# Moving every SBUF tensor of an attention block to 32 modulo 64 bytes

**Profile.** The page is one execution under the profiler, slowest core; times in us unless marked ns, Lnnn a source line. Parts: engine busy times, 40 slices in busy tenths (PEclk is TensorE's granted clock), DMA queues, the critical chain, the costliest instruction groups (busy, mean ns, idle before and its releaser), DMA issues.

```text
span 246.7 us, 3571 instructions; the slowest of 8 cores (245.6 to 246.7 us)
## 1 busy us (share of the span) xinstructions
PE 237.3 (96%) x1152; PEld 197.1 (80%) x1152; DVE 178.2 (72%) x252; ACT 131.5 (53%) x174; POOL 11.6 (5%) x13
## 2 busy tenths in 40 slices
PE   7888999899999999999999999999999999999995
PEld 7756898677888888888888888888888888888785
DVE  2489788899786885979787975979556855678231
ACT  2052659987566626674466626674565556654100
POOL 0000006800000000000000000000000000000000
PEclk9999999999999999999999999999999999999999
DMA  5920015676655229761675329261674357447741
GB/s 113 301 97 1 3 20 151 133 223 157 137 122 89 81 44 233 233 144 30 135 193 88 100 31 237 74 125 48 128 210 65 113 118 206 73 120 175 189 180 47
DMA packets 16929, 30.63 MB, mean 124 GB/s; under 512 B 1680, under 2 KB 3984, under 8 KB 16912
## 3 DMA queue, kind: packets, MB, share of 16 engines
q1 hardware_dynamic: 16768, 30.41, 50.1%
q10 hardware_dynamic: 144, 0.00, 0.0%
HBM read 9.44 MB, written 4.19 MB: 55 GB/s over the span
## 4 chain that ended last, share of the span: by engine, by line
PE 76%; DVE 7%; issue 7%; ACT 5%; DMA 3%; SPq 0%; DVEq 0%; POOL 0%; ACTq 0%; POOLq 0%
PE ps_scores L599 11%; PE ps_scores L600 11%; PE ps_scores L601 11%; PE ps_out L601 10%; PE ps_out L599 10%; PE ps_out L600 10%; PE ps_task L601 4%; PE ps_task L600 4%; PE ps_task L599 4%; DMA x_sb<-x 3%; ACT probs L392 2%; DVE bn L441 1%; DVE neg_max L490 1%; ACT pT_hi L361 1%; ACT probs L399 1%
## 5 line engine op out<-in xcount | busy, mean ns | idle before, releaser
L392 ACT ACTIVATE probs<-ps_scores,neg_max 128x1024 f32<-128x1024 f32 x32 | 35.7, 1115 | 48.4 <-DVE neg_max L490 48.4
L490 DVE TENSOR_REDUCE neg_max<-ps_scores 128x1 f32<-128x1024 f32 x32 | 39.1, 1221 | 29.7 <-PE ps_scores L601 29.7
L599 PE MATMUL ps_scores<-h_hi,mix_hi 128*128 128x512 f32 x128 | 50.5, 395 | 1.8 <-DVE mix_lo L479 1.7
L399 ACT ACTIVATE probs<-probs,row_inv 128x1024 f32<-128x1024 f32 x32 | 36.9, 1154 | 28.7 <-DVE row_inv L495 28.4
L600 PE MATMUL ps_scores<-h_lo,mix_hi 128*128 128x512 f32 x128 | 50.3, 393 | 0.0
L601 PE MATMUL ps_scores<-h_hi,mix_lo 128*128 128x512 f32 x128 | 50.0, 391 | 0.0
L601 PE MATMUL ps_out<-pT_hi,val_lo 128*128 128x512 f32 (+1 forms) x112 | 43.5, 389 | 0.0
L599 PE MATMUL ps_out<-pT_hi,val_hi 128*128 128x512 f32 (+1 forms) x112 | 43.4, 387 | 0.1
L600 PE MATMUL ps_out<-pT_lo,val_hi 128*128 128x512 f32 (+1 forms) x112 | 43.2, 386 | 0.0
L485 DVE TENSOR_TENSOR pT_lo<-moved,pT_hi 128x1024 fp32r<-128x1024 f32 x32 | 38.5, 1207 | 3.0 <-ACT pT_hi L361 3.0
L511 DVE STREAM_TRANSPOSE flipped<-probs 128x1024 f32<-128x1024 f32 x32 | 39.5, 1235 | 0.8 <-ACT probs L399 0.8
(11 more groups left out here) (63 smaller groups left out, 263.4 us busy)
## 6 DMA issues: line engine op xcount, KB each, us to landing
moved<-flipped SPq DMA_DIRECT2D x60, 256.0 KB, 4.7
y<-x SPq DMA_DIRECT2D x8, 512.0 KB, 7.6
out<-y SPq DMA_DIRECT2D x7, 512.0 KB, 5.5
x_sb<-x SPq DMA_DIRECT2D x2, 1024.0 KB, 7.0
x_sb<-x SPq DMA_DIRECT2D x4, 256.0 KB, 4.8
y<-x SPq DMA_DIRECT2D x1, 1024.0 KB, 11.1
moved<-flipped SPq DMA_DIRECT2D x8, 128.0 KB, 3.0
flipped<-qkv_w SPq DMA_DIRECT2D x1, 512.0 KB, 7.8
```

The source lines that it names most:

```text
L392: nc.scalar.activation(probs[:, s].rearrange("p (d j a) -> p d j a", d=QUARTERS, a=Q), by_quarter, ACT.Exp, bias=neg_max[:, s:s + 1], accu ...
L399: nc.scalar.mul(probs[:, s], probs[:, s], row_inv[:, s:s + 1]).then_inc(scaled, 1)
L490: nc.vector.tensor_reduce(neg_max[:, g % 2:g % 2 + 1], ps_scores[:, g % 2], AX_X, ALU.max, negate=True).then_inc(max_ready, 1)
L599: nc.tensor.matmul(dst, w_hi, m_hi, start=start, stop=False)
```

**Starting point.**

| what | before |
|---|---|
| time of 3 runs: median (lowest to highest) | 265.7 us (249.11 to 266.37) |
| time of the profiled execution | 248.28 us |
| its span, slowest core (all cores) | 246.7 us (245.6 to 246.7) |
| PE busy, matmuls | 237.3 us, 96%, x1152 |
| PEld busy, weight loads | 197.1 us, 80%, x1152 |
| DVE busy | 178.2 us, 72% |
| ACT busy | 131.5 us, 53% |
| DMA queue 1, share of 16 engines | 50.1% |
| chain that ended last | PE 76%, DVE 7%, issue 7%, ACT 5%, DMA 3% |

**Task.**

```python
h = group_norm(x, norm_w, norm_b)                 # 8 groups of 32 channels
qkv = jnp.einsum('oc,bchw->bohw', qkv_w, h)
q, k, v = jnp.split(qkv, 3, axis=1)               # q, v: (B, N, C); k: (B, C, N)
attn = jnp.einsum('bnc,bcm->bnm', q, k) * C ** (-0.5)
attn = jax.nn.softmax(attn, axis=-1)
out = jnp.einsum('bnm,bmc->bnc', attn, v)         # back to (B, C, H, W)
proj = jnp.einsum('oc,bchw->bohw', proj_w, out) + proj_b[None, :, None, None]
return x + proj
```

**Patch.** A declaration gives a tensor the next free bytes of every partition. From the sizes, with each tensor rounded up to 32 bytes and the first one at a multiple of 64, the operands lay as follows, modulo 64 bytes. Before: mixw and valw at 0; x_sb, h, mix and val at 32; probs, pT and y at 0; flipped and moved at 0. After: norm_vectors takes the first 32 bytes, all the large tensors follow it at 32, and the small ones of the norm and of the softmax come last. The sizes, the instructions and the waits stay as they are.

```diff
+        norm_vectors = sb("norm_vectors", [P, 3, CT])
+        gain_w, gain_b, out_b = (norm_vectors[:, k] for k in range(3))
         flipped = sb("flipped", [P, 2, QUARTERS, 2, RUN])
         moved = sb("moved", [P, 2, QUARTERS, 2, RUN])
...
         valw_lo = sb("valw_lo", [P, CT, C], F32R)
-        norm_vectors = sb("norm_vectors", [P, 3, CT])
-        gain_w, gain_b, out_b = (norm_vectors[:, k] for k in range(3))
         warm = sb("warm", [P, P])
 
         x_sb = sb("x_sb", [P, CT, N])
+        h_hi = sb("h_hi", [P, 2, CT, N], F32R)
+        h_lo = sb("h_lo", [P, 2, CT, N], F32R)
+
+        mix_hi = sb("mix_hi", [P, CT, N], F32R)
+        mix_lo = sb("mix_lo", [P, CT, N], F32R)
+
+
+        val_hi = sb("val_hi", [P, VALUE_RING, 2, C], F32R)
+        val_lo = sb("val_lo", [P, VALUE_RING, 2, C], F32R)
+        probs = sb("probs", [P, 2, N])
+        pT_hi = sb("pT_hi", [P, HALVES, KB, BANK], F32R)
+        pT_lo = sb("pT_lo", [P, HALVES, KB, BANK], F32R)
+        y = sb("y", [P, HALVES, CT, BANK])
+        table_warm = sb("table_warm", [P, 1])
         bn = sb("bn", [P, CT, HALVES, 6])
...
         gain = sb("gain", [P, CT])
-        h_hi = sb("h_hi", [P, 2, CT, N], F32R)
-        h_lo = sb("h_lo", [P, 2, CT, N], F32R)
-
-        mix_hi = sb("mix_hi", [P, CT, N], F32R)
-        mix_lo = sb("mix_lo", [P, CT, N], F32R)
-
-
-        val_hi = sb("val_hi", [P, VALUE_RING, 2, C], F32R)
-        val_lo = sb("val_lo", [P, VALUE_RING, 2, C], F32R)
         neg_max = sb("neg_max", [P, 2])
         row_sum = sb("row_sum", [P, 2])
         row_inv = sb("row_inv", [P, 2])
-        probs = sb("probs", [P, 2, N])
-        pT_hi = sb("pT_hi", [P, HALVES, KB, BANK], F32R)
-        pT_lo = sb("pT_lo", [P, HALVES, KB, BANK], F32R)
-        y = sb("y", [P, HALVES, CT, BANK])
-        table_warm = sb("table_warm", [P, 1])
```

**Effect.** New time over old: 0.9861, so faster.

| what | before | after |
|---|---|---|
| median of 6 runs (lowest to highest) | 257.46 us (248.39 to 266.73) | 245.69 us (245.24 to 265.31) |
| ratio, after to before | | 0.9861, 95% interval 0.9837 to 0.9885 |
| span of the profiled execution, all cores | 245.6 to 246.7 us | 242.4 to 243.9 us |
| PE busy | 237.3 us | 234.4 us |
| DVE / ACT busy | 178.2 / 131.5 us | 177.9 / 131.6 us |

Executions of either kernel fall near a lower or a higher time, some 18 to 20 us apart, so the medians depend on how many fell high; the ratio compares the lower ones of both.

What follows compares the result with a forecast made beforehand. The prediction took TensorE to bound the kernel and subtracted one term, 0.6 us, from 248.3 us, giving about 247.7 us, forecast as 248 us. The range was 245.5 to 266.5 us.

Steps and rivals of the forecast that it cites:

- TensorE bounds the kernel: Whole kernel: matmuls fill 96% of the span, with only 1.8 us idle time in the longest matmul group.
- Weight loads cost the same at either place: Weight loads on TensorE: 188 ns from mix at 32 and from mixw at 0 alike.
- The transfers to and from 32 aren't dear: Transfers between flipped and moved, 4.7 us each, go from 0 to 32 at both ends without getting dear.
- the slowdown to about 267 us: Moves at 32 double from 4.7 to 9.4 us, pT chain starves TensorE, some 19 us; slower by over 2%: 0.06.
- Within 2%, chance 0.85: Whole kernel: time stays within 2% at equal conditions, chance 0.85; faster by over 2% had 0.09.
- the only term: Value products: 312 matmuls of 512 columns fall from 397 to 395 ns, 0.6 us, 0.25% of the span.
- mix matmuls already stand at 394: Mix tasks: 96 matmuls streaming h from 32, loading mixw from 0, already take 394 ns, so little to gain.

**Why the prediction was wrong: the price of a matmul was read from one row of each product, by places modulo 64.**

The main cause: the change put the streamed and the loaded operand of every matmul at the same address modulo 256 bytes, where those of the value products (they load val and stream pT), the mix tasks (mixw, h) and the val tasks (h, valw) lay 96 bytes apart. That takes 5.7 ns off each matmul of the value products, 233.6 to 227.9 ns from start to start, 6.2 ns off those of the mix tasks, and 2.2 ns off the scores (mix, h), which agreed before but ran slow behind the others. The outcome was 0.9861 of the time before, interval 0.9837 to 0.9885. Two kernels show the cause directly. Both are the kernel before with the folded weights and pT moved to 32 modulo 64 bytes, where the other matmul operands already were, by unused bytes and, in the first, by the place of one small tensor. With those tensors 128 bytes away from the others modulo 256 the kernel took 0.9988 of the time before (0.9968 to 1.0008). With them at equal places modulo 256 it took 0.9892 (0.9873 to 0.9911), with every spacing of the changed kernel.

Point by point:

- TensorE bounds the kernel, and other engines matter only where they starve it: right. PE busy fell by 2.9 us (237.3 to 234.4) and the span by 2.8 (246.7 to 243.9). DVE and ACT busy moved by 0.3 us or less.
- Weight loads cost the same at either place: right for their own duration in scores, mix tasks and value products, 187 to 188 ns before and 188 to 189 after; in the val tasks it rose from 188 or 189 to 191 ns.
- The transfers to and from 32 aren't dear: right, the move of a quarter landed in 4.7 us both times, and the slowdown to about 267 us that was the rival didn't come. The reason given was no reason, though. It set the load of x into x_sb, at 32, in 7.0 us against the one into y, at 0, in 11.1 us; with y at 32 too that load still took 10.8 us.
- Within 2%, chance 0.85: right. The ratio is a clear gain of 1.2 to 1.6%, inside the band. The forecast time of 248 us stands beside a measured 245.7, and the forecast gain of 0.25% beside 1.4%.
- The step that failed is the size of the only term, 312 matmuls of the value products x 2 ns = 0.6 us, with next to nothing for the rest. Measured, the value products gave 2.05 us, and scores, mix tasks and val tasks together 1.7 us.

Four things in that step were wrong:

- The price. It compared one row of each product: 395 ns for scores, 397 for value products, 394 for mix tasks. But a product is three matmuls with three rows, and the rows were unlike ones: the longest of the scores and of the value products, the shortest of the mix tasks. More rows of the kernel before:

```profile
L600 PE MATMUL ps_scores<-h_lo,mix_hi 128*128 128x512 f32 x128 | 50.3, 393 | 0.0
L601 PE MATMUL ps_scores<-h_hi,mix_lo 128*128 128x512 f32 x128 | 50.0, 391 | 0.0
L599 PE MATMUL ps_out<-pT_hi,val_hi 128*128 128x512 f32 x104 | 41.1, 395 | 0.1
L600 PE MATMUL ps_out<-pT_lo,val_hi 128*128 128x512 f32 x104 | 41.0, 394 | 0.0
L599 PE MATMUL ps_task<-h_hi,mixw_hi 128*128 128x512 f32 x32 | 12.8, 400 | 1.6 <-POOL h_lo L417 1.0 <-DVE h_lo L473 0.6
L601 PE MATMUL ps_task<-h_hi,mixw_lo 128*128 128x512 f32 x32 | 12.7, 397 | 0.0
L600 PE MATMUL ps_scores<-pT_lo,val_hi 128*128 128x512 f32 x16 | 6.4, 399 | 0.0
```

  The means of three are 393 ns for scores, 395 for value products and 397 for mix tasks, so "mix matmuls already stand at 394" was a misreading, and they had as much to gain as the value products: 6.2 ns each from start to start.
- The count. The value products have 360 matmuls of 512 columns and not 312; 48 of them write into ps_scores, as the last line above shows.
- The places. The tensors lay at 32 and 128 modulo 512, so equality modulo 64 wasn't what set the scores apart from the value products; equality modulo 256 was.
- The sample. The scores, whose own operands agree, weren't at their own speed: behind a value product the first six to eight of their twelve matmuls ran at 224 to 236 ns, and only the last ones at 227. So 393 was too high a mark to measure from, and the scores, for which nothing was forecast, gave 0.84 us.

That the change gained clearly was luck. It aimed at 32 modulo 64; moving pT there alone gave nothing (0.9995), and every matmul operand there, without agreement modulo 256, 0.9988. It also happened to lay every operand at 160 modulo 512, because the large tensors, each a multiple of 512 bytes long, now follow one another.

The sum with the measured terms, for one core, by distances from start to start: value products 360 x 5.7 ns = 2.05 us, scores 382 x 2.2 ns = 0.84 us, mix tasks 94 x 6.2 ns = 0.58 us, val tasks 192 x 1.5 ns = 0.29 us (about half of this one is a short wait among them), together 3.8 us. The time from the first mix matmul to the last matmul shrank by 3.1 us, mean of the cores (227.62 to 224.55). The rest went to waits. Distances over 520 ns after the first 20 us hold 2.1 us beyond a matmul's spacing before, and 2.6 us after; those between 330 and 520 ns hold 0.3 us before and 0.5 us after; those of the first 20 us 0.1 us more after than before. TensorE comes round sooner and finds VectorE or ScalarE not quite ready. On its slowest core the kernel after has two waits of TensorE that the list of no core of the kernel before has:

```profile
PE ps_scores L599 <- ACT probs L392: 0.5, 1, 0.5
PE ps_out L599 <- DVE pT_lo L485: 0.4, 1, 0.4
```

(The columns are us in total, times, longest.) The first stands on four of the eight cores, the second on three.

Three rival reasons fell. Place 0 modulo 64 is as good as 32: with every large tensor there the kernel took 0.9884 of the time before (0.9854 to 0.9914). The order of the declarations, and the places of flipped, moved, probs and y, don't matter: the kernel with unused bytes and equal places has them all as before and still gains 1.1%. Agreement modulo 64 isn't enough: pT alone, moved to 32 modulo 64 but 128 bytes from val modulo 256, gave 0.9995 (0.9982 to 1.0009). Agreement modulo 512 isn't needed: with pT moved 256 bytes on from the changed kernel the ratio stayed at 0.9876 (0.9853 to 0.9900). The differences among the ratios from 0.9861 to 0.9892 show nothing: the intervals overlap, and the spacings are the same.

What in the chip ties the two operands together was not shown. The Trainium skill ("TensorE: Matmul & The Clock Gate", section "Step-by-step: what each phase is for") says that TensorE has two independent read ports, and that "Loading the next tile's weights doesn't steal SBUF read bandwidth from the running matmul." The traces here agree only in part: the same matmuls and weight loads run at 227.9 or 232.5 ns a matmul by nothing but the operands' relative addresses, so the two aren't wholly apart. Whether they meet in reading SBUF no run shows. The cost is small, about 2%, and the measurement decides.

**What to carry to other kernels.**

When TensorE is saturated and each matmul loads new weights, put all operands of matmuls at the same address modulo 256 bytes; here that gave 1.1 to 1.4%, and the order of the declarations or, in the kernel that kept the order, 1,024 unused bytes of a partition do it. This is shown for fp32r operands in one kernel, and for operands 64, 96, 128 and 256 bytes apart; 32 bytes apart and other types were not run. Read the cost of a matmul from start to start and matmul by matmul: a group's mean hides both a pattern that never settles and slow matmuls that a neighbouring product left behind. When groups are compared, compare the same row of each, or the mean of all. Before groups of one kernel are used as samples of two address classes, look up the actual addresses, with more bits than the theory asks for.

**What the runs showed of the hardware.**

- The spacing of 512-column matmuls with a new weight load each, at a granted clock of 1.00 (the 2.4 GHz level), settles at 227 ns when both operands agree modulo 256 bytes. Differences of 96, 128 and 64 bytes modulo 256 gave means of 233.6, 232.0 (232.5 with the folded weights moved too) and 229.8 ns in the value products. Where they don't agree, the distances repeat instead of settling: 231 231 238 ns at 96 bytes and 229 232 226 at 64. At 128 bytes it depends on what ran before: with pT and the folded weights both moved to 160, a value product behind a mix task shows 232 232 232 228 230 232 241, and one behind a val task 229 238 in turn. The Trainium skill ("TensorE: Matmul & The Clock Gate", section "Back-to-back issue gap") has about 131 ns a matmul at 512 columns for a sustained stream of load and matmul pairs, and about 216 ns as the isolated gap. The traces agree with neither: no spacing settled under 227 ns in this kernel.
- The slow spacing outlives its cause. Behind a mismatched value product, matched scores took six to eight matmuls (for one, 233 236 224 231 236 228 233 231) to come back to 227, in the kernel before; behind pT at 160 they took ten. Even in the changed kernel, a val task of 256 columns at 120 ns left the next five matmuls at 228 to 236 ns. That is 26 ns in all, each time.
- A matched product that lies 64 bytes away from its neighbours (val and pT at 224, the rest at 160 modulo 512) pays only at its borders: 0.9913 of the time before (0.9890 to 0.9936).
